# Graph kernel: the row of numbers and small one-hot rows of VectorE move into PSUM, and a sheaf layer transposes four edge pairs at once

### Which function is being tuned?

```python
def _L2_gnn_ref(x, edge_index, W1, b1, W2, b2):
    src, dst = (edge_index[0], edge_index[1])
    xs, xd = (x[src], x[dst])
    def reflection(a, b):
        h = jax.nn.relu(jnp.concatenate([a, b], axis=1) @ W1.T + b1)
        return h @ W2.T + b2
    F_s = householder(reflection(xs, xd))
    F_d = householder(reflection(xd, xs))
    L_sd = -jnp.einsum('eki,ekj->eij', F_s, F_d)
...
    coef = deg_inv_sqrt[src] * deg_inv_sqrt[dst]
    msg_s = coef[:, None] * jnp.einsum('eij,ej->ei', L_sd, xd)
    msg_d = coef[:, None] * jnp.einsum('eji,ej->ei', L_sd, xs)
    out = x - jnp.zeros_like(x).at[src].add(msg_s) - jnp.zeros_like(x).at[dst].add(msg_d)
    return jax.nn.relu(out)
```

### What was edited?

The iota that DVE compares with is copied once per stage from SBUF into a PSUM bank and read from there, in the counts, in the ranking groups of the convolution stages and in the direct sums. In the direct sums the narrow one-hot row (100 wide), which is multiplied into the 1600 wide operand, is also kept in that bank. The sheaf stage gives up a bank for it: the transposed pairs, 32 rows by 640 before, are now 128 rows by 256 (four groups of columns stacked by one transpose, the fifth by a second), next to the hidden layer's output. The weights of the hidden layer are laid out four times with zeros around them, so that five matmuls of 128 columns with 128 rows replace two of 320 columns with 32 rows. PE transposes the next group before the hidden layer of this one, and no longer waits for the copy of the next group before the vectors.

```diff
@@ histograms
+    iota = c.ps(name + "_iota", [P, P])
+        v.tensor_copy(iota[:, :], k.iota[:, :]).then_inc(cleared, 1)
...
                 v.tensor_tensor(oh_lo[o][b][:, part, :], bc(lo[:, at], [P, m, P], 2),
-                                bc(k.iota[:, :], [P, m, P], 1), ALU.is_equal).then_inc(ready, 1)
+                                bc(iota[:, :], [P, m, P], 1), ALU.is_equal).then_inc(ready, 1)
                 v.tensor_tensor(oh_hi[o][b][:, part, :], bc(hi[:, at], [P, m, NT], 2),
-                                bc(k.iota[:, 0:NT], [P, m, NT], 1), ALU.is_equal).then_inc(ready, 1)
+                                bc(iota[:, 0:NT], [P, m, NT], 1), ALU.is_equal).then_inc(ready, 1)
@@ count_before_group: the same for oh_lo and oh_hi
...
@@ DirectSums
-            self.oh_hi = [c.sb(f"{name}_ohh{b}", [P, NT]) for b in range(2)]
+            self.oh_hi = [near[:, P + b * NT:P + (b + 1) * NT] for b in range(2)]
...
+            self.iota = self.near[:, 0:P]
+            v.tensor_copy(self.iota, k.iota[:, :]).then_inc(self.laid, 1)
...
-        v.tensor_tensor(self.oh_lo[b][:, :], k.iota[:, :], k.src_lo[:, at].to_broadcast([P, P]),
+        v.tensor_tensor(self.oh_lo[b][:, :], self.iota, k.src_lo[:, at].to_broadcast([P, P]),
                         ALU.is_equal).then_inc(self.made, 1)
-        v.tensor_tensor(self.oh_hi[b][:, :], k.iota[:, 0:NT], k.src_hi[:, at].to_broadcast([P, NT]),
+        v.tensor_tensor(self.oh_hi[b], self.iota[:, 0:NT], k.src_hi[:, at].to_broadcast([P, NT]),
                         ALU.is_equal).then_inc(self.hot, 1)
         v.wait_ge(self.hot, m + 5)
-        v.tensor_tensor(self.wide[b][:, :, :], bc(self.oh_hi[b][:, :], [P, NT, D], 2),
+        v.tensor_tensor(self.wide[b][:, :, :], bc(self.oh_hi[b], [P, NT, D], 2),
                         M[:, bass.ds(d, 1), 0:D].to_broadcast([P, NT, D]), ALU.mult).then_inc(self.made, 1)
@@ sheaf_edges
-        pairT = c.sb(name + "_pairT", [2 * D, 2, GRP * P // 2])
-        hid = c.sb(name + "_hid", [P, 2, GRP * P // 2])
-        both = c.ps(name + "_pTV", [P, 1024])
-        pT, pV = both[0:2 * D, 0:GRP * P], both[:, GRP * P:GRP * P + GRP * 2 * D]
-        pH = c.ps(name + "_pH", [P, 2, 512])
-        sums = DirectSums(c, name + "d", wide)
+        pairT = c.sb(name + "_pairT", [P, 2, P])
+        hid = c.sb(name + "_hid", [P, GRP * P])
+        mid = c.ps(name + "_pHT", [P, 1024])
+        pH, pT = mid[:, 0:GRP * P], mid[:, GRP * P:GRP * P + 2 * P]
+        pV = c.ps(name + "_pV", [P, GRP * 2 * D])
+        sums = DirectSums(c, name + "d", wide, c.ps(name + "_near", [P, 512])[:, :])
...
-                        for g in range(GRP):
-                            mm = pe.transpose(pT[:, g * P:(g + 1) * P],
-                                              pair[:, g, :, :].rearrange("p n d -> p (n d)"), k.ident[:, :])
-                        mm.then_inc(transposed, 1)
+                        pe.transpose(pT[:, 0:P], pair[:, 0:STACK, :, :].rearrange("p g n d -> p (g n d)"),
+                                     k.ident[:, :])
+                        pe.transpose(pT[0:2 * D, P:2 * P], pair[:, STACK, :, :].rearrange("p n d -> p (n d)"),
+                                     k.ident[:, :]).then_inc(transposed, 1)
...
-                        pe.wait_ge(copied, n + 1)
-                        for h in range(2):
-                            mm = pe.matmul(pH[:, h, 0:HALF], w1[:, :], pairT[:, h, :], start=True, stop=True)
+                        for g in range(GRP):
+                            mm = pe.matmul(pH[:, g * P:(g + 1) * P], w1[:, g % STACK, :], pairT[:, g // STACK, :],
+                                           start=True, stop=True)
                         mm.then_inc(hidden, 1)
...
                     def group_step(q, d=None, half=0):
+                        pe.wait_ge(copied, i * NG + q + 1)
+                        transpose(i * NG + q + 1)
                         hidden_layer(i * NG + q)
-                        transpose(i * NG + q + 1)
                         if d is not None:
                             sums.tensor(pe, i - 1, d, half)
-                        pe.wait_ge(copied, i * NG + q + 2)
                         vectors(i * NG + q)
```

More of the change, by code:

```diff
@@ L705, in vector_first @@
         v.memset(oh_lo[0][0][:, 0:2, :], 0.0).then_inc(cleared, 1)
-        v.wait_ge(cleared, 1)
+        v.tensor_copy(iota[:, :], k.iota[:, :]).then_inc(cleared, 1)
+        v.wait_ge(cleared, 2)
     def vector(v, ch, i, q, b, landed):
@@ L1088, in count_before_group, with vector_first @@
     r5 = c.sb(name + "_r5", [P, GRP])
-    rowed, hot, hotT, looked, added, copied, ranked = (
-        c.sem(name + s) for s in ("_rowed", "_hot", "_hotT", "_looked", "_added", "_copied", "_ranked"))
+    rowed, hot, hotT, looked, added, copied, ranked, laid = (
+        c.sem(name + s) for s in ("_rowed", "_hot", "_hotT", "_looked", "_added", "_copied", "_ranked", "_laid"))
+    def vector_first(v):
+        v.tensor_copy(iota[:, :], k.iota[:, :]).then_inc(laid, 1)
+        v.wait_ge(laid, 1)
     def vector(v, ch, i, q):
@@ L1096, in vector @@
         v.wait_ge(added, n + 1)
-        v.tensor_tensor(oh_lo[:, :, :], bc(k.src_lo[:, at], [P, GRP, P], 2), bc(k.iota[:, :], [P, GRP, P], 1),
+        v.tensor_tensor(oh_lo[:, :, :], bc(k.src_lo[:, at], [P, GRP, P], 2), bc(iota[:, :], [P, GRP, P], 1),
                         ALU.is_equal).then_inc(hot, 1)
         ch(v.tensor_tensor(oh_hi[:, :, :], bc(k.src_hi[:, at], [P, GRP, NT], 2),
-                           bc(k.iota[:, 0:NT], [P, GRP, NT], 1), ALU.is_equal))
+                           bc(iota[:, 0:NT], [P, GRP, NT], 1), ALU.is_equal))
         v.wait_ge(rowed, n + 1)
@@ L1138, in scalar @@
             a.activation(table[:, :], pT[:, 0:NT], ACT.Copy).then_inc(copied, 1)
-    return Side(vector, tensor, 3, [(q0, q0 + groups, False)], tensor_first=tensor_first, scalar=scalar,
+    return Side(vector, tensor, 3, [(q0, q0 + groups, False)], vector_first=vector_first, tensor_first=tensor_first,
+                scalar=scalar,
                 tensor_rows=tensor_rows)
@@ L1315, with __init__, vector_first @@
     BANKS = 4
-    def __init__(self, c, name, wide):
-        self.wide = wide
+    def __init__(self, c, name, wide, near=None):
+        self.wide, self.near = wide, near
         self.oh_lo = [c.sb(f"{name}_ohl{b}", [P, P]) for b in range(2)]
-        self.oh_hi = [c.sb(f"{name}_ohh{b}", [P, NT]) for b in range(2)]
+        if near is None:
+            self.oh_hi = [c.sb(f"{name}_ohh{b}", [P, NT])[:, :] for b in range(2)]
+        else:
+            self.oh_hi = [near[:, P + b * NT:P + (b + 1) * NT] for b in range(2)]
         self.acc = c.ps(name + "_acc", [P, self.BANKS, 512])
-        self.made, self.added, self.hot, self.out_sem = (
-            c.sem(name + s) for s in ("_made", "_added", "_hot", "_outs"))
+        self.made, self.added, self.hot, self.out_sem, self.laid = (
+            c.sem(name + s) for s in ("_made", "_added", "_hot", "_outs", "_laid"))
         self.w = NT // self.BANKS
-    def vector_first(self, v):
+    def vector_first(self, v, k):
+        self.iota = k.iota[:, :]
+        if self.near is not None:
+            self.iota = self.near[:, 0:P]
+            v.tensor_copy(self.iota, k.iota[:, :]).then_inc(self.laid, 1)
+            v.wait_ge(self.laid, 1)
         for b in range(2):
@@ L1412, in sheaf_edges @@
                                       "_hidden", "_relued", "_vectored", "_evacuated"))
-        HALF = GRP * P // 2
+        STACK = P // (2 * D)
         with k.nc.Block() as block:
@@ L1446, in _ @@
                 ch(v.memset(carry[:, 0:D], 0.0))
-                sums.vector_first(v)
+                sums.vector_first(v, k)
                 def take_off(out, y, n, part):
@@ L1565, in transpose, with hidden_layer @@
                         pe.nop(nofuse=True)
-                        for g in range(GRP):
-                            mm = pe.transpose(pT[:, g * P:(g + 1) * P],
-                                              pair[:, g, :, :].rearrange("p n d -> p (n d)"), k.ident[:, :])
-                        mm.then_inc(transposed, 1)
-                    def hidden_layer(n):
-                        pe.wait_ge(copied, n + 1)
-                        for h in range(2):
-                            mm = pe.matmul(pH[:, h, 0:HALF], w1[:, :], pairT[:, h, :], start=True, stop=True)
+                        pe.transpose(pT[:, 0:P], pair[:, 0:STACK, :, :].rearrange("p g n d -> p (g n d)"),
+                                     k.ident[:, :])
+                        pe.transpose(pT[0:2 * D, P:2 * P], pair[:, STACK, :, :].rearrange("p n d -> p (n d)"),
+                                     k.ident[:, :]).then_inc(transposed, 1)
+                    def hidden_layer(n):
+                        for g in range(GRP):
+                            mm = pe.matmul(pH[:, g * P:(g + 1) * P], w1[:, g % STACK, :], pairT[:, g // STACK, :],
+                                           start=True, stop=True)
```

(24 more changed lines are left out.)

### Where does the old version spend its time?

How to read it: one execution, slowest core, us unless ns; L and a number is a source line. 1 busy time by engine, 2 the same in 40 slices (tenths; PEclk the granted TensorE clock), 3 DMA queues, 4 the chain that set the end, 5 groups by cost and what they waited for, 6 DMA issues and landing times. The chain is left out here.

```text
span 40736.7 us, 266258 instructions
## 1 busy us (share of the span) xinstructions
PE 14724.5 (36%) x71326; PEld 10947.2 (27%) x71326; DVE 16057.3 (39%) x34560; ACT 2590.7 (6%) x3901; POOL 22101.9 (54%) x20275
## 2 busy tenths in 40 slices
PE   1111100111110265664666433334333343256664
PEld 1101000100000254553555322222222222134443
DVE  2323337232234555663666422223322233334443
ACT  0000000000000000000000000000000000033331
POOL 5776750555553355654666555544555544477773
PEclk5555555555555577776777656666666666577775
DMA  2000012110112211110111100000000000100001
GB/s 44 13 12 13 13 26 104 18 21 19 21 21 63 68 24 24 27 24 18 27 26 27 22 9 9 9 9 8 11 9 9 9 8 10 49 16 14 14 14 46
DMA packets 1117656, 946.20 MB, mean 23 GB/s; under 512 B 609085, under 2 KB 1060309, under 8 KB 1092309
## 3 DMA queue, kind: packets, MB, share of 16 engines
q1 hardware_dynamic: 468516, 706.27, 5.7%
q0 software_dynamic: 646368, 201.76, 4.4%
q10 hardware_dynamic: 1872, 28.29, 0.2%
HBM read 506.74 MB, written 428.17 MB: 23 GB/s over the span
## 5 line engine op out<-in xcount | busy, mean ns | idle before, releaser
L1152 POOL DMA_INDIRECT messages<-se_M,se_rstage x2625 | 2852.2, 1087 | 4721.9 <-DVE se_M L1533 3615.0
L494 POOL DMA_INDIRECT g1g_G<-tab,g1g_stage x3125 | 3766.8, 1205 | 1778.3 <-issue 1022.6
L494 POOL DMA_INDIRECT g2g_G<-tab,g2g_stage x3125 | 2954.3, 945 | 2575.2 <-DMA maxes<-g2g_S 1309.9
L1152 POOL DMA_INDIRECT messages<-pe_M,pe_rstage x2625 | 3120.6, 1189 | 1184.9 <-issue 792.0
L494 POOL DMA_INDIRECT c1c_G<-tab,c1c_stage x2125 | 2549.9, 1200 | 1952.2 <-DMA scan<-c1c_G 1164.9
L494 POOL DMA_INDIRECT se_G<-tab,se_stage x3125 | 3005.7, 962 | 1084.8 <-issue 1072.1
L494 POOL DMA_INDIRECT c2c_G<-tab16b,c2c_stage x2125 | 2575.3, 1212 | 1760.7 <-DMA scan<-c2c_G 911.8
L1478 DVE TENSOR_TENSOR se_V<-se_pTV,s_b 128x160 f32 (+1 forms) x625 | 202.9, 325 | 7290.3 <-remote 4495.5
L1567 PE MATMUL se_pTV<-ident,se_pair 128*32 128x128 f32 x3125 | 591.3, 335 | 5410.2 <-DVE se_pair L1474 3240.0
L1053 DVE SCALAR_TENSOR_TENSOR g2gh_junk<-g2gh_pB,g2gh_src_f,earlier 128x128 f32<-128x128 f32 (+4 forms) x2625 | 1459.5, 614 | 2753.6 <-remote 2070.1
L739 PE MATMUL g1gh_acc<-g1gh_oh_hi,g1gh_oh_lo 128*128 128x100 bf16 x6250 | 774.8, 274 | 4594.3 <-issue 3499.9
(11 more groups left out here) (607 smaller groups left out, 34126.5 us busy)
## 6 DMA issues: line engine op xcount, KB each, us to landing
scans<-g1w_W SPq DMA_DIRECT2D x25, 3187.5 KB, 10.0
c1cm_row<-match SPq DMA_DIRECT2D x500, 128.0 KB, 2.9
c2cm_row<-match SPq DMA_DIRECT2D x500, 128.0 KB
edges<-g2g_G SPq DMA_DIRECT2D x25, 2062.5 KB, 6.4
g2w_G<-edges SPq DMA_DIRECT2D x25, 2062.5 KB, 11.6
scans<-g2w_W SPq DMA_DIRECT2D x25, 2062.5 KB, 7.3
g1g_G<-tab,g1g_stage POOLq DMA_INDIRECT x3125
g2g_G<-tab,g2g_stage POOLq DMA_INDIRECT x3125
```

The source lines that it names most:

```text
L494: g.indirect_dma_start(out=G[b][:, t, :], out_offset=None, in_=table, in_offset=bass.IndirectOffsetOnAxis(ap=stage[b][:, t:t + 1], axis=0) ...
L1152: g.indirect_dma_start(out=view, in_=M[b][:, DC + t, :], in_offset=None, out_offset=bass.IndirectOffsetOnAxis(ap=stage[b][:, t:t + 1], axis=0)
```

### What were the times without the change?

| | us |
|---|---|
| median of three runs (lowest, highest) | 40838.74 (40739.19, 41110.45) |
| profiled execution, its own time | 40738.54 |
| span of the profile | 40736.7 |
| POOL busy | 22101.9 (54%) |
| DVE busy | 16057.3 (39%) |
| PE busy | 14724.5 (36%) |
| ACT busy | 2590.7 (6%) |

### What was predicted before the run?

POOL's indirect DMAs were taken to set the pace where the change acts. Gains of 150 us in g1g, 100 in the product stage and 200 in the sheaf, 450 off 40,838.74, gave about 40,390 us, range 39,500 to 41,000.

### Faster or slower?

The edit cost 7.3% of the run time.

The changed kernel takes 43,785.09 us (median of ten runs), the kernel before 40,773.74 us (median of ten): a ratio of 1.073, 95% interval 1.0703 to 1.0756. The kernel became slower by about 3,010 us.

The account below looks back on a forecast made before the run.

Parts of the forecast that it names:

- the strongest way to the other side: Product stage: unheld POOL slows PE and ACT, 15 us longer per chunk; sheaf saves nothing; about 41,100 us in all.
- the hold: g1g and product stage: DVE with two SBUF operands holds POOL's DMAs off, 1205 and 1189 ns against 945 in g2g.
- the count stage: First attention stage (g1g): shorter POOL DMAs save 812 us at face value, of which 150 us was taken.
- The reasoning on waits: Other engines work mostly while POOL stands still; once unheld, POOL must wait for that work, as 1310 us in g2g.
- 100 us of gain: Product stage: up to 640 us at face value, outer products keeping about a third; 100 us was taken.
- the sheaf stage: Sheaf group loop, where POOL waits 3615 us for messages: shorter transposes and copy were to save 200 us.
- 0.4 us of gain a step: Sheaf stage: net saving for each of 20 groups of a chunk that run while POOL waits, over 25 chunks.
- weight loads: Sheaf group loop: five weight loads instead of two come in, counted within the net 0.4 us saved per group.

### Why was the prediction wrong?

The prediction was 40,390 us in a range of 39,500 to 41,000 us, with 41,100 us as the strongest way to the other side. The changed kernel took 43,785 us, 7.3% more than the kernel before.

**The main cause.** VectorE's instructions with two SBUF operands held GpSimd's indirect DMAs back, and TensorE kept its pace beside the held DMAs. With one operand in PSUM GpSimd gathers at its full rate, one DMA each 1.25 us, and some 20 to 30 us into a gather TensorE falls to about 8 matmuls in 20 us, where it has 70 to 100 otherwise. The work of a chunk is no less, so it moves behind the gather, and GpSimd waits for it. Most of the loss, 2.33 of 3.07 ms, lies in the two convolution stages, and four kernels show the cause there:

- With only the two operands of these stages back in SBUF they took 4322 and 4222 us, where the changed kernel's code for them took 4971 and 4702 us on the same chip. The whole kernel was at 1.026 of the kernel before.
- With each row made a second time from SBUF for nothing they took 4296 and 4091 us on that chip, though VectorE had 0.8 ms more to do.
- With a 0.43 or 0.65 us memset of GpSimd behind each of their gathers, and the rows left in PSUM, they took 3965 and 4517 us where the changed kernel took 5670 and 5560 us on the same chip. The whole was at 1.000 of the kernel before.
- With a memset so short that the DMAs still came each 1.34 us they took 5322 and 5231 us, no less than the 4971 and 4702 us without it.

So in these stages it is how closely the DMAs follow one another that matters, and the hold was one way of spacing them. What it is that TensorE lacks meanwhile isn't shown.

**Right: the hold exists and the change removes it.** The prediction read it from the mean DMA of 1205 ns in the first attention stage against 945 ns in the second. After the change it is 946 ns, and 1000 ns instead of 1189 ns in the product stage. The Trainium skill, SBUF — State Buffer, § SBUF: two separate sides, says that a VectorE instruction with two SBUF inputs and a GpSimd operation that reads SBUF lock each other out: whichever starts first has the shared ports until it ends. This trace agrees: 1205 ns fell to 946 ns when one of VectorE's inputs went to PSUM.

**Right in kind, too large in size: the count stage.** The prediction said that of 812 us at face value only 150 us would be seen in the first attention stage, since the others do their work while GpSimd stands still. GpSimd's busy time fell by 812 us there (3766.8 to 2954.9), its idle time before these DMAs rose by 709 us, and the stage became 30 us shorter.

**The step that failed: the convolution stages had no term.** The reasoning on waits was applied only to the stages where a gain was in view. The convolution stages, in which the diff changes two of VectorE's instructions of each group, were put at nothing without a reason, and they lost 1065 and 1265 us. Yet the kernel before showed the signs: DMAs of 1200 and 1212 ns, so held, and windows in which TensorE has 99 and 86 matmuls beside GpSimd's DMAs while VectorE is busy, and 9 when VectorE is not. From "the others work only while GpSimd is held or waits" it follows that fewer holds can make such a stage longer. The prediction named this for the product stage alone, as the way to the other side, with 15 us per chunk. There it came: GpSimd's waits for ScalarE's messages rose from 393 to 1115 us, and the stage became 252 us longer, 10 us per chunk, where 100 us of gain were forecast. No kernel had the rows of the product stage alone back in SBUF, so its cause is argued from the other stages.

**Wrong: the sheaf stage.** 200 us of gain were forecast from shorter transposes and a shorter copy; it lost 550 us. Both became shorter, as forecast: two transposes of 0.30 and 0.27 us instead of five, and a copy of 376 instead of 692 ns. But with the rows of its direct sums alone put back into SBUF the stage took 352 us less, 11,693 against 12,045 us on the same chip, and its scatters were held more again (mean DMA 1112 ns against 1045 ns). So most of the loss goes with the hold that is gone. The other changes of the stage cost something too. VectorE's evacuations (one a group) in the kernel before, in the part of a chunk in which GpSimd waits:

```profile
30323.23 0.33 DVE L1478 TENSOR_TENSOR se_V<-se_pTV,s_b 128x160 f32 x1 [0.83 <-PE se_pTV L1581]
30328.86 0.33 DVE L1478 TENSOR_TENSOR se_V<-se_pTV,s_b 128x160 f32 x1 [0.85 <-PE se_pTV L1581]
30334.91 0.32 DVE L1478 TENSOR_TENSOR se_V<-se_pTV,s_b 128x160 f32 x1 [0.82 <-PE se_pTV L1581]
```

And in the changed kernel, with the wait of PE's first transpose:

```profile
32441.01 0.33 DVE L1494 TENSOR_TENSOR se_V<-se_pV,s_b 128x160 f32 x1 [3.29 <-PE se_pV L1596]
...
32441.96 0.30 PE L1582 MATMUL se_pHT<-ident,se_pair 128*128 128x128 f32 x1 [1.12 <-DVE se_pair L1490]
...
32447.36 0.33 DVE L1494 TENSOR_TENSOR se_V<-se_pV,s_b 128x160 f32 x1 [1.68 <-PE se_pV L1596]
...
32448.69 0.30 PE L1582 MATMUL se_pHT<-ident,se_pair 128*128 128x128 f32 x1 [1.48 <-DVE se_pair L1490]
...
32454.11 0.33 DVE L1494 TENSOR_TENSOR se_V<-se_pV,s_b 128x160 f32 x1 [1.64 <-PE se_pV L1596]
```

A group step takes 5.63 and 6.05 us in these lines before, and 6.35 and 6.75 us after. Over the whole stage the steps shorter than 9 us take 6.15 us on average before and 6.71 us after. They take 6.76 us with the rows back in SBUF, so this part does not come from the rows. TensorE now begins a step with the transpose, which waits 1.1 to 1.5 us for VectorE's pair, while before the hidden layer stood in front of it and filled most of that wait. For some 20 such steps of 25 chunks 0.56 us would be 0.56 x 20 x 25 = 280 us, an estimate. Where the forecast had 0.4 us of gain a step, there was 0.56 us of loss.

The steps beside a gather became longer as well. The same evacuations, first before, then after:

```profile
30087.76 0.33 DVE L1478 TENSOR_TENSOR se_V<-se_pTV,s_b 128x160 f32 x1 [69.71 <-issue]
30163.34 0.33 DVE L1478 TENSOR_TENSOR se_V<-se_pTV,s_b 128x160 f32 x1 [70.78 <-issue]
...
32186.87 0.32 DVE L1494 TENSOR_TENSOR se_V<-se_pV,s_b 128x160 f32 x1 [63.99 <-remote]
32270.91 0.33 DVE L1494 TENSOR_TENSOR se_V<-se_pV,s_b 128x160 f32 x1 [79.34 <-remote]
```

A step of 75.6 us has 27 matmuls in the trace and a step of 84.0 us has 30, one each 2.80 us in both. The new layout has three fewer transposes, but ten matmul records for the hidden layer instead of four. The prediction counted these as weight loads only. No kernel had the old order or the old layout alone, and the parts add up to more than the stage lost, so the split is not settled.

### What carries over to other kernels?

When an engine that feeds transfers is slowed by another, ask what its slowness does for the rest before you take it away: look in short windows how many instructions the other engines start at each of its rates. In the two convolution stages a gather that was spread evenly over the chunk (3965 and 4517 us) beat one that ran first and then waited (5670 and 5560 us). And a term belongs in the sum for every stage that the diff touches, above all where it looks too small to count.

### What did the runs show of the hardware?

- TensorE slows down beside gathers of 128 rows by GpSimd that follow one another closely, and not at once. The table has its matmuls in steps of 20 us from the first gather of a chunk, medians over the chunks of the first convolution stage, counted in the traces. Where the limit lies between 1.34 and 1.55 us is open, and even spacing may matter beside the mean rate.

| kernel | a DMA each | matmuls per 20 us |
|---|---|---|
| before | 1.25 us, but often held by VectorE | 80, 86, 87, 83, 89, 39 |
| changed | 1.25 us | 80, 25, 8, 7, 7 |
| changed, short memset behind each gather | 1.34 us | 80, 47, 48, 24, 11, 15 |
| changed, 0.43 us memset behind each gather | 1.55 us or more | 80, 66, 78, 71, 76, 76 |

- At its slowest TensorE starts one matmul with its weight load each 2.80 us, in both stages looked at: 128x512 ones in the first convolution stage (16,194.74 and 16,197.54 us), and the 27 of a group step of the sheaf stage in the kernel before (27 x 2.80 = 75.6 us) or the 30 in the changed one (84.0 us). Beside the gather such a step takes 75.6 us, and 5.63 to 6.05 us when GpSimd waits. VectorE is hardly slowed in itself: from its evacuation to the start of its 1600 wide product it takes 3.0 to 4.1 us beside the gather and 3.0 us otherwise.
- What TensorE lacks is open. The DMA queues in a slow stretch of the sheaf stage, 30,120 to 30,240 us of the kernel before:

```profile
## 3 DMA queue, kind: packets, MB, share of 16 engines
q0 software_dynamic: 3003, 0.82, 8.0%
```

Only GpSimd's own transfers move, in 8.0% of the engines' time, and no packet of the instruction queues. The Trainium skill, Runtime: NRT & Kernel Launch, § Instruction fetch mechanics, says that a sequencer fetches its instructions by a DMA queue of its own in blocks of 16 KiB. No such block was under way here, so the trace does not bear out that such fetches queue behind the gathers in this stretch.
- The granted clock is 0.50 (1.2 GHz) in the window of the first convolution stage of the changed kernel in which TensorE has 8 matmuls, and 0.90 of full speed (2.4 GHz), a mean of the two levels, in the one with 103. A 128x512 matmul took 0.59 us in the slow stretch, so the lower clock does not account for the 2.80 us from start to start.
- The same code of the convolution stages took 5622 and 5534 us in one trace and 5670 and 5560 us in another, but 4971 and 4702 us in a third on another chip, where the gathers were held more (mean 1137 and 1161 ns against 1046 ns). Whether the chip is the reason isn't shown: there is one trace on it.
